# Reading the next slot's experts between the two layers instead of at the head of the slot

**Profile.** One profiled execution on the slowest core, in us unless ns is written; L12 is line 12 of the kernel. 1 busy time (PEld: TensorE's weight loads), 2 busy tenths in 40 slices (PEclk: granted clock), 3 DMA queues, 4 the chain that ended last, 5 costly groups with the idle time before them and its releaser, 6 DMA issues.

```text
span 1584.1 us, 44361 instructions
## 1 busy us (share of the span) xinstructions
PE 1278.3 (81%) x13752; PEld 1070.3 (68%) x13753; DVE 1198.1 (76%) x3621; ACT 741.1 (47%) x1472; POOL 587.8 (37%) x616
## 2 busy tenths in 40 slices
PE   2863666666666627999999999999999999999655
PEld 1342444444444426888888888888889889999654
DVE  5379999999999876777777777777777777777544
ACT  1364555464555613444444444444444444444333
POOL 0046555656556551333333333333333333333200
PEclk9566565666656658999999999999999999999866
DMA  6021323323233211221111111111111111111299
GB/s 174 25 94 44 117 101 100 107 96 119 100 100 105 73 51 48 70 60 45 42 44 44 42 44 42 45 42 44 44 42 42 39 37 37 41 41 34 83 394 372
DMA packets 94498, 127.65 MB, mean 81 GB/s; under 512 B 17178, under 2 KB 65586, under 8 KB 94456
## 3 DMA queue, kind: packets, MB, share of 16 engines
q1 hardware_dynamic: 64248, 72.00, 14.8%
q0 software_dynamic: 17280, 34.13, 6.0%
q10 hardware_dynamic: 12928, 20.97, 3.6%
HBM read 57.42 MB, written 54.65 MB: 71 GB/s over the span
## 4 chain that ended last, share of the span: by engine, by line
PE 66%; DVE 14%; issue 7%; ACT 6%; DMA 5%; DVEq 1%; SPq 1%; POOL 1%; ACTq 0%; POOLq 0%
PE banks L587 9%; PE banks L596 8%; PE banks L597 8%; PE banks L595 8%; PE banks L589 8%; PE banks L588 8%; PE banks L550 4%; DMA arena<-expert_out 3%; PE banks L520 3%; DVE arena L796 3%; PE banks L534 3%; ACT arena L704 2%; ACT arena L687 2%; DVE small L796 1%; DVE bn L863 1%
## 5 line engine op out<-in xcount | busy, mean ns | idle before, releaser
L1203 POOL DMA_INDIRECT expert_out<-arena x284 | 293.1, 1032 | 606.5 <-DVE arena L799 558.7
L597 PE MATMUL banks<-weights,arena 128*128 x2272 | 399.9, 219 | 0.0
L595 PE MATMUL banks<-weights,arena 128*128 x2272 | 399.9, 219 | 0.0
L596 PE MATMUL banks<-weights,arena 128*128 x2272 | 399.9, 219 | 0.0
L749 ACT ACTIVATE arena<-banks 128x1024 f32<-128x1024 f32 x284 | 290.7, 1024 | 182.8 <-PE banks L589 181.5
L796 DVE TENSOR_TENSOR arena<-arena 128x1024 f16<-128x1024 f32 (+2 forms) x325 | 362.9, 1117 | 11.0
L1182 POOL DMA_INDIRECT sorted_rows<-arena,pos x256 | 262.1, 1024 | 286.9 <-issue 157.6
L1124 DVE CAST arena<-arena 128x1024 f16<-128x1024 f32 x284 | 200.4, 706 | 200.0 <-ACT arena L749 199.9
L587 PE MATMUL banks<-arena,weights 128*128 128x256 f16 (+1 forms) x1504 | 336.7, 248 | 3.1 <-issue 0.5
L588 PE MATMUL banks<-arena,weights 128*128 128x256 f16 (+1 forms) x1504 | 335.6, 247 | 0.0
L589 PE MATMUL banks<-arena,weights 128*128 128x256 f16 (+1 forms) x1504 | 335.6, 247 | 0.0
(11 more groups left out here) (142 smaller groups left out, 1834.8 us busy)
## 6 DMA issues: line engine op xcount, KB each, us to landing
arena<-sorted_rows SPq DMA_DIRECT2D x284, 66.0 KB
arena<-in_x SPq DMA_DIRECT2D x32, 512.0 KB
residual<-arena SPq DMA_DIRECT2D x32, 512.0 KB, 3.0
arena<-expert_out SPq DMA_DIRECT2D x32, 512.0 KB, 6.8
out<-arena ACTq DMA_DIRECT2D x32, 512.0 KB, 6.1
expert_out<-arena POOLq DMA_INDIRECT x284
residual<-in_L_ffn_W ACTq DMA_DIRECT2D x8, 512.0 KB, 10.1
sorted_rows<-arena,pos POOLq DMA_INDIRECT x256
```

The lines of the kernel that those rows point to most:

```text
L595: pe.matmul(o, a, hi, start=False, stop=False, skip_group_check=True)
L596: pe.matmul(o, b, hi, start=False, stop=False, skip_group_check=True)
L597: return pe.matmul(o, a, lo, start=False, stop=c == FC - 1, skip_group_check=True)
L1203: pool.indirect_dma_start(tokens_dram[:, :], bass.IndirectOffsetOnAxis(ap=row_in[s][:, n, TOKEN:TOKEN + 1].bitcast(U32), axis=0), expert_o ...
```

**Starting point.**

| what | value |
|---|---|
| median of 3 runs | 1591.28 us (1591.14 to 1591.82) |
| profiled execution, its own time | 1585.91 us |
| its span in the profile | 1584.1 us |
| TensorE busy, 1000 to 1220 us (paired) | 217.06 of 220 us, granted clock 1.00 |
| TensorE busy, 1220 to 1330 us (unpaired) | 106.47 of 110 us, granted clock 1.00 |
| weight loads idle before the transposes (L550), 650 to 1460 us | 25.1 us in 70 gaps |
| of these 1000 to 1220 us, and 1220 to 1460 us | 4.7 us in 14, and 13.5 us in 38 |
| layer 1 matmuls, paired (L587 to L589) | one starts each 0.11 us |
| layer 2 matmuls (L595 to L597) | one starts each 0.056 us |

**Computes.**

```python
x = x + conv_gate(layernorm_over_channels(x))          # (32, 128, 32, 32)
t = to_tokens(x); xt = layernorm(t)
logits = layernorm(xt) ... @ Wr + br                    # router, 8 experts
top_p, top_idx = top_k(softmax(logits), 2)
h = gelu(einsum('end,edh->enh', xe, W1) + b1)           # 128 -> 512
y = einsum('enh,ehd->end', h, W2) + b2                  # 512 -> 128
t = t + (weights[:, :, None] * y_of_the_two).sum(axis=1)
```

**Patch.** The expert numbers of slot s + 1 are read after layer 1 of slot s. Slot s - 1 still needs its numbers in layer 2 then, so there are three sets of registers instead of two. The first slot's are read once ahead of everything. Where s + 1 is 6, the table's column is that of slot 0 of the next round.

```diff
-            chosen = [[[... for m in range(2)] for n in range(HALVES)] for r in range(2)]
+            chosen = [[[... for m in range(2)] for n in range(HALVES)] for r in range(3)]
             def read_experts(i, s):
-                packed = pe.value_load(table[0:1, bass.ds(i * ENTRY + s, 1)])
+                packed = pe.value_load(table[0:1, bass.ds(i * ENTRY + (s // UNROLL * ENTRY + s % UNROLL), 1)])
...
             def round_of_tiles(i, paired, paired_last, slots=UNROLL, first=False, last=False):
                 for s in range(slots):
-                    read_experts(i, s)
                     if not (last and s == slots - 1):
                         turn_tile(i, s + 1)
                     layer1(i, s, paired)
+                    if not (last and s == slots - 1):
+                        read_experts(i, s + 1)
                     if not (first and s == 0):
                         layer2(i, s - 1, paired if s else paired_last)
                 if last:
                     layer2(i, slots - 1, paired)
 
             turn_tile(0, 0)
+            read_experts(0, 0)
             round_of_tiles(0, True, True, first=True)
```

More of the change, by code:

```diff
@@ L551, in turn_tile @@
                 mm.then_inc(tile_turned, 1)
-            chosen = [[[pe.alloc_register(f"expert{r}{n}{m}") for m in range(2)] for n in range(HALVES)] for r in range(2)]
+            chosen = [[[pe.alloc_register(f"expert{r}{n}{m}") for m in range(2)] for n in range(HALVES)] for r in range(3)]
             def read_experts(i, s):
-                packed = pe.value_load(table[0:1, bass.ds(i * ENTRY + s, 1)])
+                packed = pe.value_load(table[0:1, bass.ds(i * ENTRY + (s // UNROLL * ENTRY + s % UNROLL), 1)])
                 for n in range(HALVES):
                     for m in range(2):
-                        pe.reg_alu(chosen[s % 2][n][m], packed, EXPERT_DIGIT[n][m], ALU.arith_shift_left)
+                        pe.reg_alu(chosen[s % 3][n][m], packed, EXPERT_DIGIT[n][m], ALU.arith_shift_left)
                 for n in range(HALVES):
                     for m in range(2):
-                        pe.reg_alu(chosen[s % 2][n][m], chosen[s % 2][n][m], (E - 1) * EXPERT_BYTES, ALU.bitwise_and)
+                        pe.reg_alu(chosen[s % 3][n][m], chosen[s % 3][n][m], (E - 1) * EXPERT_BYTES, ALU.bitwise_and)
             def address(expert, block, low, last_first):
@@ L581, in layer1 @@
                     for n in range(1 if paired else HALVES):
-                        at = [[address(chosen[r][n][m], c, low, True) for low in range(2)] for c in range(FC)]
+                        at = [[address(chosen[s % 3][n][m], c, low, True) for low in range(2)] for c in range(FC)]
                         part = slice(0, HALVES * P) if paired else slice(n * P, (n + 1) * P)
@@ L604, in layer2 @@
                     for n in range(1 if paired else HALVES):
-                        at_b2 = address(chosen[r][n][m], B2_BLOCK, 0, False)
-                        at = [[address(chosen[r][n][m], FC + c, low, False) for low in range(2)] for c in range(FC)]
+                        at_b2 = address(chosen[s % 3][n][m], B2_BLOCK, 0, False)
+                        at = [[address(chosen[s % 3][n][m], FC + c, low, False) for low in range(2)] for c in range(FC)]
                         bias = weight(at_b2, B2_BLOCK, 0, False)
```

**Estimate beforehand.** The prediction took TensorE to bound the routed part. From 1591.3 us it subtracted 5 us for starts of paired rounds and 5 us for unpaired rounds, giving about 1581.5 us, between 1571 and 1592.

**Effect.** The kernel now needs 2.7% less time.

The changed kernel takes 1548.89 us (median of 4, 1546.35 to 1551.72) against 1591.21 us for the kernel before: a ratio of 0.9734 with a 95% interval of 0.9715 to 0.9754.

A forecast was written before the change was run, and what follows sets the result against it.

The forecast's parts named there:

- TensorE bounds this part and only its starvation counts: Routed part, 1000 to 1220 us: TensorE is busy 217.06 of 220 us at clock 1.00; only its starved time counts.
- the read's cost at the head within a paired round is already hidden: Slot heads within paired rounds: the load is mostly hidden, as transposes' weights follow layer 2's last ones by 0.19 us.
- the starts of rounds cost more, and that the load adds to the loop's branch there: Paired round starts: branch and load add up, 0.46 us more; some 0.35 us back in 15 rounds, 5 us.
- the moved read costs nothing in the paired rounds: Between the layers, paired rounds: the load stands behind matmuls starting 0.11 us apart and should cost nothing.
- the unpaired rounds win a third to a half of 12 us: Unpaired heads cost about 12 us above the hidden case; a new gap between layers leaves 5 us gained.
- the read could show at the new place, the way to a slower kernel: Between the layers: shorter lead, load shows in all 142 slots, some 0.1 us each (14 us); about 1600 us; slower: 0.10.

**Why the prediction was wrong.**

Forecast were 1581.5 us, with 5 us gained in the paired rounds and 5 us in the unpaired ones; measured were 1548.9 us, with 38.4 and 2.1 us gained in these slots in the traces.

**That TensorE bounds this part and only its starvation counts: right.** The 40.5 us that the slots gained in the traces are gaps of TensorE that closed, and its clock was granted in full (1.00) in the slots of both kernels.

**That the read's cost at the head within a paired round is already hidden: wrong, and this is the step that failed.** The prediction looked only at the interval from layer 2's last weight load to the transposes, 0.19 us, and took that for what a hidden read looks like. It is 0.06 us when nothing starves; and, which weighs more, the 0.45 us from the first transpose to layer 1 have no term in the sum at all. The row of the two transposes says 0.43 us and so hides the wait in it. In the changed kernel the same two transposes take 0.22 us from start to start. So 0.23 us stood open behind the transposes in every slot, in front of layer 1's first weights, marked "issue" 82 times in the waits from 650 to 1150 us. Per paired slot the change gave back 0.18 us ahead of the transposes and 0.23 us behind them, 0.41 us, where the sum had 5 us for the starts of 15 rounds, or 0.05 us a slot. Over the 95 paired slots in the traces it comes to 38.4 of the 40.5 us.

**That the starts of rounds cost more, and that the load adds to the loop's branch there: half right.** The transposes' weights followed layer 2's last ones by 0.65 us at the start of a round and by 0.19 us within one. The 0.46 us extra were real and went away, all of them and not 0.35 us as forecast. The branch needs no cover of its own once the read is gone from behind it: the head of every round looks like any other now. Behind the branch the load of the kernel before began only 8 matmuls ahead of the array, at 13 of the 15 starts of looped paired rounds, against 15 in most other slots; 7 matmuls of layer 2 are 0.39 us of the 0.46. So the branch shortened the lead, and only with register work behind it did that show: with the table load alone put back at the head, a gap of 0.2 us came back at the starts of looped rounds and nowhere else in the paired slots of these rounds.

**That the moved read costs nothing in the paired rounds: right.** It begins 17 matmuls ahead of the array, which at 0.109 us each is 1.85 us, and it and the addresses behind it need 1.05 + 0.18 us. With two reads in a row there, which last 1.80 us, the paired slots did begin to show a gap, 0.12 us (and the kernel took 1595.8 us).

**That the unpaired rounds win a third to a half of 12 us: wrong on both sides, and the small error that is left is luck.** Their heads cost 0.58 us a slot above the case in which nothing starves, about 27 us in 46 slots and not 12, for the same reason as above. And 0.52 us of it came back between the layers, where the matmuls of layer 1 start each 0.056 us in these rounds and the lead of 17 matmuls lasts 0.95 us against 1.23 us of read and 0.2 us of addresses. What was won is 2.1 us in the traces, for 5 in the sum.

**That the read could show at the new place, the way to a slower kernel: right as a mechanism, with no case in the paired rounds.** It does show if the lead there is short; this happened in the 46 unpaired slots only, where it just replaced the old gap.

The main cause of the outcome: the read of the expert numbers holds TensorE's sequencer for 1.08 us in a paired slot, and the sequencer is 17 matmuls ahead of the array when it begins. Behind layer 2 these last 0.95 us, so the read and the register work for layer 1 after it left TensorE idle for 0.41 us a slot; behind the paired layer 1 they last 1.85 us and cover it all. Two runs show that it is the length of the matmuls in front that matters and the length of the register work, not the head: with the whole read put between the halves of layer 2 (matmuls 0.056 us apart) the kernel took 1579.8 us beside 1589.5 us for the kernel before, with a gap of 0.34 us on average at the new place in the paired slots and none at the head; and with the read cut in two, the table load left at the head and the decoding moved between the layers, it took 1531.6 us, since each part is then shorter than the lead, except at the starts of looped rounds. Not shown is what sets the lead at 15 to 17 matmuls; no run varied it.

**What to carry to other kernels.**

In these kernels register work on TensorE's sequencer was free as long as it was shorter than the time that the matmuls issued before it lasted. Count the matmuls by which the sequencer is ahead and multiply by the time between two starts at that place; put the register work behind the longest instructions, and where there are only short ones, cut it into pieces each shorter than the lead. To find what it costs, measure from the start of the last instruction in front to the start of the first one behind the whole cluster of register work, and compare each step with the same step where nothing can starve: a row that merges two instructions (0.43 us for two transposes) may hold a wait. A repeated operation in an experiment must be counted in the trace before its time is divided by two.

**What the runs showed of the hardware.**

- A register operation of TensorE's sequencer is recorded with 0.03 us, but they follow each other at 0.093 us; a table load of one word from SBUF takes 0.30 us (median), with its address and the eight operations of the unpaired decoding 1.23 us in all. The six small integer operations of the paired decoding (0.56 us) cost more than the memory access that they decode.
- The lead counts in instructions and not in time: 15 or 16 matmuls at the start of the table load, in layer 1 (0.109 us apart) as in layer 2 (0.056 us apart), paired as unpaired. The exception is a loop's start, with 8 behind the branch.
- Two transposes of float32 (128 x 128) start 0.11 us apart and take 0.22 us in the stream when fed in time.
- GpSimd's rows for the scattered stores went from 1.03 to 1.36 us each (L1203 before, L1206 after), 94 us more in all, in a kernel that is 42 us faster; the engine was not on the path, and what lengthened them was not looked into.
